# Loading a 128-row tile of a matrix by two transfers instead of four

## The diff under test

A tile is loaded as two halves (2048 columns, 8 KB of each row) instead of four quarters (1024 columns, 4 KB). The first tile keeps its quarters, with semaphores of their own. The halves of tile t+3 are issued after the chunks 3 and 7 of tile t, where the quarters were issued after the chunks 1, 3, 5 and 7. ScalarE waits for a half ahead of the first of its two parts.

```diff
-    adj_v = adj.rearrange("(t p) (h k) -> t h p k", p=P, h=PARTS)
+    adj_q = adj.rearrange("(t p) (h k) -> t h p k", p=P, h=PARTS)
+    adj_v = adj.rearrange("(t p) (h k) -> t h p k", p=P, h=2)
...
-        s_nat = [[sem(f"nat{b}{h}_loaded") for h in range(PARTS)] for b in range(NATS)]
+        s_nat0 = [sem(f"nat_first_part{h}_loaded") for h in range(PARTS)]
+        s_nat = [[sem(f"nat{b}{h}_loaded") for h in range(2)] for b in range(NATS)]
...
             def load_nat(t, h):
-                sp.dma_start(nat_part(t, h), adj_v[t, h]).then_inc(s_nat[t % NATS][h], 16)
+                sp.dma_start(nat[t % NATS][:, h * NODES // 2:(h + 1) * NODES // 2], adj_v[t, h]).then_inc(s_nat[t % NATS][h], 16)
...
             for h in range(PARTS):
-                load_nat(0, h)
+                sp.dma_start(nat_part(0, h), adj_q[0, h]).then_inc(s_nat0[h], 16)
...
             for t in range(1, NATS):
-                for h in range(PARTS):
+                for h in range(2):
                     load_nat(t, h)
...
                     store_piece(t, q)
-                    if q % 2 and t + NATS < TILES:
+                    if q in (3, 7) and t + NATS < TILES:
                         sp.wait_ge(s_turned, CHUNKS * t + q + 1)
-                        load_nat(t + NATS, q // 2)
+                        load_nat(t + NATS, q // 4)
...
             def row_magnitudes(t, h):
-                act.wait_ge(s_nat[t % NATS][h], 16 * (t // NATS + 1))
+                if t == 0:
+                    act.wait_ge(s_nat0[h], 16)
+                elif h % 2 == 0:
+                    act.wait_ge(s_nat[t % NATS][h // 2], 16 * (t // NATS + (t % NATS > 0)))
```

## The program it belongs to

```python
for _ in range(3):                       # NUM_ROUNDS, layer 0; the last u is not used
    v = mlp(adj @ u, uv_W1, ..., uv_b3)  # three 128x128 layers with leaky ReLU
    u = mlp(adj @ v, vu_W1, ..., vu_b3)
x = layernorm(x + v)
a = 0.5 * adj; a[n, n] += 0.5            # alpha = 0.5
x = layernorm(x + relu((a / a.sum(1)[:, None]) @ x @ W.T + b))
x = layernorm(x + x @ W_self.T + (adj @ x) @ W_neigh.T + b)
h = relu(adj @ (f1[:, None] * (adj @ (x @ W1))))
x = layernorm(x + adj @ (f2[:, None] * (adj @ (h @ W2))))
```

## Where the time went without the edit

| what | value |
|---|---|
| time, median of 3 runs | 2151.53 us (2151.18 to 2151.77) |
| profiled execution, its time / its span | 2150.93 us / 2149.1 us |
| TensorE, VectorE, ScalarE busy, share of the span | 98%, 54%, 22% |
| granted TensorE clock, mean | 0.997 |
| ScalarE busy, 50 to 100 us, and 150 to 200 us (of 50 us each) | 45.82 us, 42.84 us |
| TensorE busy, the same two stretches | 46.43 us, 50.00 us |
| DMA share and rate, the same two stretches | 1.02 at 388 GB/s, 1.00 at 344 GB/s |
| idle time of ScalarE put down to loads of `adj`, in all | 7.2 us, 4 times |
| waits of SyncE's stores for VectorE (L739), up to 440 us | 231.9 us, 204 times |
| loads of `adj`: issues, median from issue to landing | 128 of 512 KB, 6.3 us |

### Profiler output for the unedited kernel

The page is one execution under the profiler, slowest core; times in us unless marked ns, Lnnn a source line. Parts: engine busy times, 40 slices in busy tenths (PEclk is TensorE's granted clock), DMA queues, the critical chain, the costliest instruction groups (busy, mean ns, idle before and its releaser), DMA issues.

```text
span 2149.1 us, 33759 instructions
## 1 busy us (share of the span) xinstructions
PE 2115.0 (98%) x13556; PEld 1193.2 (56%) x13556; DVE 1160.5 (54%) x2412; ACT 480.7 (22%) x874; POOL 47.6 (2%) x114
## 2 busy tenths in 40 slices
PE   6999999999999999999999999999999999999998
PEld 5889999944445444444444444554454444444444
DVE  7898888744335334433753764574353353343356
ACT  7988877511002101100210100010000000000000
POOL 0000000000000000000000000000000000000000
PEclk9999999999999999999999999999999999999999
DMA  9999999746653663665366356466637636746793
GB/s 353 385 367 340 334 309 301 260 194 219 240 210 118 244 249 142 211 246 201 139 244 250 114 216 252 162 219 258 242 118 269 262 135 225 266 170 231 257 368 129
DMA packets 114169, 507.58 MB, mean 236 GB/s; under 512 B 12768, under 2 KB 18272, under 8 KB 70112
## 3 DMA queue, kind: packets, MB, share of 16 engines
q1 hardware_dynamic: 112096, 499.14, 64.0%
q0 software_dynamic: 1920, 6.29, 0.9%
HBM read 434.08 MB, written 71.30 MB: 235 GB/s over the span
## 4 chain that ended last, share of the span: by engine, by line
PE 93%; DVE 4%; ACT 2%; issue 1%; POOL 0%; DVEq 0%; POOLq 0%; ACTq 0%
PE bank L1015 27%; PE bank L1016 27%; PE bank L1017 27%; PE bank L1026 4%; PE bank L1111 2%; PE bank L1089 2%; PE bank L1096 2%; PE bank L1144 1%; ACT ysum L563 1%; DVE blocks L733 0%; ACT blocks L595 0%; DVE y_part L773 0%; DVE blocks L739 0%; PE bank L1142 0%; PE bank L1140 0%
## 5 line engine op out<-in xcount | busy, mean ns | idle before, releaser
L1015 PE MATMUL bank<-blocks,x_parts 128*128 128x512 f16 (+1 forms) x3836 | 1182.0, 323 | 10.3 <-DVE blocks L739 7.7
L1016 PE MATMUL bank<-blocks,x_parts 128*128 128x512 f16 (+1 forms) x3836 | 1182.0, 323 | 0.0
L1017 PE MATMUL bank<-blocks,x_parts 128*128 128x512 f16 (+1 forms) x3836 | 1181.3, 323 | 0.0
L773 DVE SCALAR_TENSOR_TENSOR y_part<-bank,x_undo,y_part 128x512 f32<-128x512 f32 x545 | 408.4, 749 | 714.8 <-PE bank L1017 714.5
L1015 PEld LDWEIGHTS bank<-blocks,x_parts 128*128 128x128 f16 x3836 | 376.4, 98 | 303.7 <-issue 16.7
L1016 PEld LDWEIGHTS bank<-blocks,x_parts 128*128 128x128 f16 x3836 | 376.3, 98 | 298.2 <-issue 21.9
L1017 PEld LDWEIGHTS bank<-blocks,x_parts 128*128 128x128 f16 x3836 | 376.4, 98 | 292.2
L649 ACT ACTIVATE x_parts<-x_f,x_scale 128x512 f16<-128x512 f32 x80 | 57.8, 722 | 647.7 <-DVE x_scale L716 647.7
L739 DVE TENSOR_TENSOR blocks<-bank,blocks 128x512 f16<-128x512 f32 x256 | 172.1, 686 | 39.1 <-ACT blocks L595 37.1
L1026 PE MATMUL bank<-ident,blocks 128*128 128x128 f32 x1024 | 158.6, 279 | 15.2 <-DVE blocks L733 15.2
L595 ACT ACTIVATE blocks<-bank 128x512 f16<-128x512 f32 x256 | 149.9, 596 | 58.0 <-PE bank L1026 54.5
(11 more groups left out here) (86 smaller groups left out, 777.5 us busy)
## 6 DMA issues: line engine op xcount, KB each, us to landing
blocks<-adjT SPq DMA_DIRECT2D x343, 1024.0 KB, 4.8
blocks<-adj SPq DMA_DIRECT2D x128, 512.0 KB, 6.3
adjT<-blocks SPq DMA_DIRECT2D x256, 256.0 KB, 5.7
x_f<-x POOLq DMA_DIRECT2D x16, 256.0 KB, 5.2
x<-x_f POOLq DMA_DIRECT2D x8, 256.0 KB, 4.0
result<-x_f SPq DMA_DIRECT2D x8, 256.0 KB, 4.7
mat<-mats SPq DMA_DIRECT2D x1, 704.0 KB, 13.0
vec<-rowvecs SPq DMA_DIRECT2D x1, 256.0 KB, 5.9
```

What stands on the lines that cost most here:

```text
L773: nc.vector.scalar_tensor_tensor(y_part[:, i, :], src, x_undo[:, s % 2, c:c + 1], y_part[:, i, :], ALU.mult, ALU.add).then_inc(s_evict, 1)
L1015: nc.tensor.matmul(to, x_parts[:, s % 2, k, 0, :], head, start=start, stop=False)
L1016: nc.tensor.matmul(to, x_parts[:, s % 2, k, 0, :], tail, start=False, stop=False)
L1017: return nc.tensor.matmul(to, x_parts[:, s % 2, k, 1, :], head, start=False, stop=stop)
```

## Forecast, written ahead of the run

ScalarE was taken to set the pace from about 20 to 70 us, TensorE from 150 us. A later start (plus 1.0 us) and less lead (plus 0.3) took 2151.5 to 2152.8 us, range 2150.8 to 2155.5.

## Measured

New time over old: 1.002, so close to no change.

| | before | after |
|---|---|---|
| time, median (17 runs each, 2149.53 to 2152.73 and 2153.59 to 2157.26) | 2151.24 us | 2155.33 us |
| ratio after / before | | 1.002, 95% interval 1.0013 to 1.0028 |
| span of the profiled execution | 2149.1 us | 2153.9 us |
| idle time of ScalarE put down to loads of `adj` | 7.2 us, 4 times | 16.0 us, 13 times |
| DMA rate between 40 and 150 us | 382 GB/s | 361 GB/s |

The change cost 4.1 us, clear of the noise. The timeline of ScalarE in the kernel after shows where (start, length, line, operation; in brackets the idle time before it and what ended it). The first four rows answer to the four of the earlier trace rows; the fifth and sixth are the magnitudes for which ScalarE waits on the second half of tile 4 and on the first half of tile 5.

A forecast was written before the change was run, and what follows sets the result against it.

The forecast's parts named there:

- The direction and the bound: Whole kernel: slower, 2151.5 to 2152.8 us; ScalarE sets the pace from about 20 to 70 us, TensorE from 150 us.
- The saved issues: SyncE: 62 of 128 issues of about 0.47 us removed; buys nothing, as SyncE mostly waits for VectorE's tails.
- The start: Tile 1: a half lands near 18.6 us, the pair of magnitudes ends near 21.2 instead of 19.7 us; plus 1.0 us.
- the term for the shorter lead: First half of tile 4: 9.1 us of lead against 11.0, landing 8.9 in the median; few halves late, plus 0.3 us.
- bandwidth is on nobody's path: About 20 to 70 us: DMA engines full but no engine waits for them, so better use by longer pieces buys nothing.
- The strongest way to slower: Tiles 4 to 13: halves land at 10.2 us, ScalarE waits 0.5 to 1 us twenty times; about 2159 us; slower chance 0.11.

## Afterwards

### Why the prediction was right or wrong

**The main cause.** The change made the kernel slower by 4.1 us (2155.33 against 2151.24) because a half, as one transfer of 1 MB (8 KB of each row) beside the stores, lands 11.1 us after its issue (median), and where it comes late ScalarE needs it 9.2 to 11.5 us after. ScalarE then waits for halves eight times at the tiles 4 to 12, 7.8 us in all, where it had not waited for a load before. It is shown by loading each half as two transfers of 512 KB, with the moments of issue and the joint wait left as they are: 2151.0 us, 381 GB/s instead of 361, both transfers there 8.6 us after the first issue, and no wait behind tile 1 beyond a gap of 0.38 us that was there before. Both traces have the late start, and both are given 1.6 us back by TensorE's clock near 72 us, so neither makes the difference between the two.

**The direction and the bound were right.** The forecast was a small loss, 2152.8 us in a range of 2150.8 to 2155.5, with ScalarE setting the pace up to 70 us and the lead of a half (from its issue to its use) cut to some 9 us. The first half of tile 4 was issued 9.2 us before ScalarE was free for it (41.72 to 50.91 us). Nothing changed where TensorE is busy without a gap: from tile 13 to the end of the first sweep the two traces stay 4.7 us apart. That the time lies within the range is in part luck: in the profiled execution TensorE's clock gave 1.6 us back, which no step of the forecast knew of.

**The saved issues bought nothing that shows,** as forecast: 62 of 128 issues of loads fell away, but SyncE's time to issue one store rose from 320 to 977 ns. Why it rose isn't shown.

**The start was sized nearly right.** The forecast was 1.0 us, as the two quarters of tile 1 come as one half; the trace shows 1.4 to 1.5 us, and 0.3 more at tile 3, in a gap that is put down to no load.

**The step that failed is the term for the shorter lead.** It read: a quarter lands in 7.6 us, twice the bytes add 1.3 us, so 8.9 in the median, plus 0.3 us. A half landed in 11.1 us, and late halves cost 4.5 us where 0.3 was forecast (1.96 at tiles 4 and 5, 2.56 at tiles 8 to 13). Adding the bytes at the old rate takes the rate as given. That comes out for two transfers of 512 KB issued together, both there after 8.6 us, but not for the same bytes as one transfer. The engines were busy all the time (share 1.02 at 388 GB/s between 50 and 100 us before), with no reserve to carry a slower mix: rate, landing of the loads and landing of the stores moved together. The forecast's "bandwidth is on nobody's path" was true of the kernel before and stopped being true with the change.

**The strongest way to slower was the mechanism that came:** every half of ten tiles late, with a landing of 10.2 us and a time of 2159 us, at a chance of 0.11 for a loss of over 0.2%. The halves landed later still (11.1 us), but only eight were late and not twenty, and 1.6 us were given back, so the loss came out at 0.19%, just under that mark.

**The sum of the trace:** 1.50 us at the start, 0.30 at tile 3, 1.96 at tiles 4 and 5, 1.63 given back by TensorE's clock near 72 us, 2.56 at tiles 8 to 13: 4.69 us, and the spans differ by 4.8 us.

**The rivals.** That the later issue costs the time is ruled out: quarters issued at the later moments took 2151.03 us. That the lead plays no part is ruled out as well: with the halves issued 1 to 2 us earlier the kernel took 2152.74 us, though the rate stayed at 363 GB/s. Two transfers of 512 KB differ from one of 1 MB in size and in the length of their pieces (4 KB and 8 KB of a row). The size counts without the length: 1 MB transfers made of 4 KB pieces ran at 354 GB/s and took 2159.1 us, the same pieces in 512 KB transfers at 371 GB/s and 2155.9 us, though some 1.6 us of that may be TensorE's clock. But there the size was worth 0.8 us of landing (10.3 against 9.5 us for both pieces), where one 8 KB transfer against two of 4 KB pieces was worth 2.5 (11.1 against 8.6). So what part the length of 8 KB has stays open; halves loaded by transfers of 64 rows could not tell, for these were slow with pieces of either length (2169.0 and 2166.7 us). What in the queue makes the larger transfers slow beside stores was not found.

The Trainium skill, in "DMA: Bandwidth & Descriptors", section "Rules for kernel authors", says for maximal bandwidth to use 128 partitions and 1 MiB or more in a DMA. The traces don't agree for a queue that loads and stores at once: transfers of 1 MB, which had the longer pieces as well, went at 361 GB/s where those of 512 KB went at 382. The same section says to issue a DMA early and wait for it late; the run with the halves issued earlier agrees, with 2152.74 us against 2155.33.

### What to carry to other kernels

A DMA share of 1 with no engine waiting was not slack here: it was a queue that just kept up, and the landing time, of the stores too, moved when the transfers changed (from 6.4 to 9.6 us for a store). Before merging transfers in such a stage, compare the lead of each load (from its issue to the moment at which its user is free for it) with the longest landing, and don't count on a margin of tenths: here an issue 1 to 2 us earlier ended the waits of tiles 4 to 11. If a merge makes loads late, splitting them again at the same moments of issue tells at once whether the moment or the transfer is at fault.

### What the runs showed of the hardware

Beside stores the larger transfers were slower; ahead of them they were not. The table by stretches (busy time of each engine, TensorE's granted clock, DMA share, GB/s), first of the kernel before, then after: between 16 and 22 us, ahead of the first store (near 26 us), the rate is 425 GB/s with halves and 408 with quarters; between 50 and 60 us it is 367 against 410.

```profile
core 0: us, PE busy (x) PEld busy (x) DVE busy (x) ACT busy (x) POOL busy (x), PEclk, DMA share, GB/s
16.00:22.00 6.00, 0.86 (x5) 0.46 (x3) 4.30 (x8) 4.15 (x7) 0.41 (x1) 1.00 1.02 408
50.00:60.00 10.00, 9.77 (x133) 8.84 (x132) 9.48 (x21) 9.62 (x20) 0.00 (x0) 1.00 1.04 410
70.00:72.00 2.00, 2.00 (x17) 2.00 (x16) 1.56 (x5) 1.63 (x3) 0.00 (x0) 0.50 1.07 387
72.00:74.00 2.00, 2.00 (x22) 1.93 (x21) 1.43 (x3) 0.90 (x3) 0.00 (x0) 0.68 1.04 362
```

```profile
16.00:22.00 6.00, 1.69 (x8) 1.29 (x7) 4.11 (x6) 2.65 (x5) 0.41 (x1) 1.00 1.02 425
50.00:60.00 10.00, 9.40 (x122) 8.20 (x119) 8.33 (x18) 8.56 (x18) 0.00 (x0) 1.00 1.03 367
70.00:72.00 2.00, 0.00 (x0) 0.00 (x0) 2.00 (x4) 2.00 (x5) 0.00 (x0) 1.00 0.98 396
72.00:74.00 2.00, 1.42 (x22) 1.44 (x23) 1.93 (x6) 0.90 (x4) 0.00 (x0) 1.00 1.05 385
```

The same rows show TensorE's clock. Near 70 us it waits 2.60 us for VectorE's `z`, before and after alike:

```profile
68.81 0.22 PE L1015 MATMUL bank<-blocks,x_parts 128*128 128x128 f16 x1 [2.60 <-DVE z L788]
```

```profile
72.58 0.22 PE L1020 MATMUL bank<-blocks,x_parts 128*128 128x128 f16 x1 [2.60 <-DVE z L793]
```

In the kernel before, the granted clock then falls to 0.50 (1.2 of 2.4 GHz) between 70 and 72 us and is at 0.68 in the next 2 us; after the change, and with the halves as pairs of 512 KB, it stays at 1.00. At the lower clock ScalarE waits for TensorE's transposes, where it has no such wait after the change:

```profile
72.36 0.60 ACT L595 ACTIVATE blocks<-bank 128x512 f16<-128x512 f32 x1 [0.50 <-PE bank L1026]
...
73.98 0.60 ACT L595 ACTIVATE blocks<-bank 128x512 f16<-128x512 f32 x1 [0.74 <-PE bank L1026]
```

This gives 1.6 us back to the change: with the pairs the distance to before falls from 1.7 to 0.04 us there, and without it they would have kept the loss of the start. In seven of the ten traces the clock fell at this place; it stayed at 1.00 with the change, with the pairs, and with the quarters 0 and 2, and 1 and 3, in transfers of 512 KB. What decides it isn't shown. So a delay of 1.6 us ahead of such a wait may or may not reach the end, and differences of that size in this kernel are not read from one trace.

Transfers on 64 of the 128 partitions were slow even as 4 KB pieces: the kernel took 2166.7 us, and the first magnitudes of tile 1, which wait for two quarters in four such transfers, began 5.0 us later than before, where two transfers on all partitions made it 2.1 us.
